# Expert layers: the down products with the activations as stationary operand, output bias by a one-hot product

### Which function is being tuned?

```python
# gated experts
h = jnp.einsum('td,edh->eth', xf, W0) + b0[:, None, :]
g = jax.nn.silu(jnp.einsum('td,edh->eth', xf, W1) + b1[:, None, :])
y = jnp.einsum('eth,ehd->etd', h * g, W2) + b2[:, None, :]
out = jnp.einsum('te,etd->td', combine.reshape(n * s, NUM_EXPERTS), y)
...
# MLP experts
for e in range(n_exp):
    h = jax.nn.gelu(flat @ W1[e] + b1[e], approximate=False)
    out = out + combine[:, e:e + 1] * (h @ W2[e] + b2[e])
```

### What does the change do?

The down product now takes the hidden chunk as stationary and the weights as moving operand, so that its sum has tokens in partitions. ScalarE's eviction and TensorE's output transpose are gone; VectorE copies the sum as it is. The bias is a product of its own that opens the sum: a one-hot column over the 8 experts, broadcast to 128 tokens, with the 8 rows of output biases. Those rows are made in the first stage, from two loads of single elements, two transposes and a ScalarE copy; the one-hot is made by VectorE in each stage's routing.

```diff
--- before.py
+++ after.py
@@ -149,7 +149,7 @@
         TRS = banks[6:8]
         TR = TRS[0]
         YD = [banks[4][:, 0:TS], banks[5][:, 0:TS]]
-        XT, YO = banks[6][:, 0:TS], banks[7][:, 0:TS]
+        XT = banks[6][:, 0:TS]
         OFFS, TOTS, TABLE = banks[4][:, 0:E], banks[4][:, E:2 * E], banks[4][:, 64:64 + NA]
 
 
@@ -178,8 +178,12 @@
         over = sb("over", [P, E], I32)
         room = sb("room", [P, E])
         upto = sb("upto", [P, E])
-        te_cmp = sb("te_cmp", [1, NTILE, E])
-        te_f = sb("te_f", [1, NTILE])
+        te_cmp = sb("te_cmp", [E, NTILE, E])
+        te_f = sb("te_f", [E, NTILE])
+        tile_is = sb("tile_is", [E, NTILE])
+        expert_at = sb("expert_at", [E, 1])
+        b2_cols = sb("b2_cols", [P, 2, E])
+        b2_rows = sb("b2_rows", [E, 2, D])
         te_i = sb("te_i", [1, NTILE], I32)
         pos = sb("pos", [P, 2, NT])
         pos_i = sb("pos_i", [P, 2 * NT], I32)
@@ -204,11 +208,11 @@
             with ExitStack() as place:
                 return [place.enter_context(nc.sbuf_tensor(n, s, d)) for n, s, d in tensors]
 
-        xm_tok, xT_sb, wt, eq_a, oh_a, oh_b, xg, xt, act_ring, hid, yt, yo, y_in, sh_tok, mix_w, cv_w = shared_place(
+        xm_tok, xT_sb, wt, eq_a, oh_a, oh_b, xg, xt, act_ring, hid, yo, y_in, sh_tok, mix_w, cv_w = shared_place(
             ("xm_tok", [P, NT, D], F32), ("xT_sb", [P, NBLK, BC], F32), ("weights", [P, WSLOTS, GLU_COLS], F32),
             ("eq_a", [P, 2 * NT, NA], F32), ("oh_a", [P, 2 * NT, NA], R32), ("oh_b", [P, 2 * NT, P], R32),
             ("xg", [P, XSLOTS, D], F32), ("xt", [P, 2, TS], F32), ("act_ring", [P, 4, TS], F32),
-            ("hid", [P, 4, TS], F32), ("yt", [P, 2, TS], F32), ("yo", [P, NTILE, D], F32),
+            ("hid", [P, 4, TS], F32), ("yo", [P, NTILE, D], F32),
             ("y_in", [P, 2, NT, D], F32), ("sh_tok", [P, NT, D], F32),
             ("mix_w", [P, 2, 1024], F32), ("cv_w", [P, 512], F32))
         xa_h, xa_l, win_h, win_l, q_sb, k_sb, v_sb, y_sb, scores, probs, probsT, rowmax, rowsum, rowinv, wo_T = shared_place(
@@ -301,7 +305,7 @@
             slot = j % WSLOTS
             pack = glu_pack if m.gated else mlp_pack
             if j >= WSLOTS:
-                sp.wait_ge(sem(st + "_ysb"), st.at("_ysb", j - WSLOTS + 1))
+                sp.wait_ge(sem(st + "_dn"), st.at("_dn", HC * (j - WSLOTS + 1)))
             e = sp.value_load(te_i[0:1, j:j + 1], min_val=0, max_val=E - 1)
             sp.dma_start(wt[:, slot, 0:m.cols], pack[:, bass.ds(e * m.cols, m.cols)]).then_inc(
                 sem(st + f"_w_in{slot}"), 16)
@@ -382,6 +386,10 @@
 
             for b in range(NBLK):
                 enter(b)
+            if n == 0:
+                act.wait_ge(sem("b2_turned"), 1)
+                act.activation(b2_rows[:, :, :], banks[0][0:E, 0:2 * D].rearrange("e (i d) -> e i d", i=2),
+                               ACT.Copy).then_inc(sem("b2_set"), 1)
             act.wait_ge(sem(st + "_gap"), st.at("_gap", 1))
             act.activation(tanh_gap[:, :], gap[:, :], ACT.Tanh, scale=0.5).then_inc(sem(st + "_tanh"), 1)
             if not m.gated:
@@ -410,13 +418,6 @@
                                bias=wt[:, j % WSLOTS, m.bias_act + c:m.bias_act + c + 1]).then_inc(
                     sem(st + ("_act" if m.gated else "_hid")), 1)
 
-            def tile_out(j):
-                act.wait_ge(sem(st + "_dn"), st.at("_dn", HC * (j + 1)))
-                if j >= 2:
-                    act.wait_ge(sem(st + "_yT"), st.at("_yT", j - 1))
-                act.activation(yt[:, j % 2, :], YD[j % 2], ACT.Identity,
-                               bias=wt[:, j % WSLOTS, m.bias_out:m.bias_out + 1]).then_inc(sem(st + "_ysb"), 1)
-
             tile_in(0)
             for j in range(NTILE):
                 chunk(j, 0)
@@ -424,10 +425,7 @@
                 if j + 1 < NTILE:
                     tile_in(j + 1)
                 chunk(j, 2)
-                if j:
-                    tile_out(j - 1)
                 chunk(j, 3)
-            tile_out(NTILE - 1)
 
 
         def moe_pe(pe, n, st, m):
@@ -457,6 +455,11 @@
                     enter(b + 1)
                 ins = gates(b)
             ins.then_inc(sem(st + "_logits"), 1)
+            if n == 0:
+                pe.wait_ge(sem("b2_in"), 32)
+                for i in range(2):
+                    ins = nc.tensor.transpose(banks[0][0:E, i * D:(i + 1) * D], b2_cols[:, i, :], ident[:, :])
+                ins.then_inc(sem("b2_turned"), 1)
             if not m.gated:
                 for b in range(NBLK):
                     nc.tensor.matmul(banks[b][:, :], ones_sq[0:1, :], shared_row[0:1, :], start=True, stop=False)
@@ -486,6 +489,8 @@
             def up(j, c):
                 k, slot = HC * j + c, j % WSLOTS
                 if c == 0:
+                    if n == 0 and j == 0:
+                        pe.wait_ge(sem("b2_set"), 1)
                     pe.wait_ge(sem(st + "_xt"), st.at("_xt", j + 1))
                     pe.wait_ge(sem(st + f"_w_in{slot}"), st.at(f"_w_in{slot}", 16 * (j // WSLOTS + 1)))
                 if k >= 4:
@@ -502,17 +507,14 @@
             def down(k):
                 j, c = k // HC, k % HC
                 pe.wait_ge(sem(st + "_hid"), st.at("_hid", k + 1))
-                if c == 0 and j >= 2:
-                    pe.wait_ge(sem(st + "_ysb"), st.at("_ysb", j - 1))
+                if c == 0:
+                    if j >= 2:
+                        pe.wait_ge(sem(st + "_yo"), st.at("_yo", j - 1))
+                    nc.tensor.matmul(YD[j % 2], tile_is[:, j:j + 1].broadcast_to([E, TS]), b2_rows[:, int(not m.gated), :],
+                                     start=True, stop=False)
                 o = m.ups * 512 + c * P
-                nc.tensor.matmul(YD[j % 2], wt[:, j % WSLOTS, o:o + P], hid[:, k % 4, :],
-                                 start=c == 0, stop=c == HC - 1).then_inc(sem(st + "_dn"), 1)
-
-            def tile_out(j):
-                pe.wait_ge(sem(st + "_ysb"), st.at("_ysb", j + 1))
-                if j:
-                    pe.wait_ge(sem(st + "_yo"), st.at("_yo", j))
-                nc.tensor.transpose(YO, yt[:, j % 2, :], ident[:, :]).then_inc(sem(st + "_yT"), 1)
+                nc.tensor.matmul(YD[j % 2], hid[:, k % 4, :], wt[:, j % WSLOTS, o:o + P],
+                                 start=False, stop=c == HC - 1).then_inc(sem(st + "_dn"), 1)
 
             tile_in(0)
             for j in range(NTILE):
@@ -521,14 +523,10 @@
                     k = HC * j + c - LAG
                     if k >= 0:
                         down(k)
-                    if c == 0 and j >= 2:
-                        tile_out(j - 2)
                     if c == 1 and j + 1 < NTILE:
                         tile_in(j + 1)
-            tile_out(NTILE - 2)
             for k in range(HC * NTILE - LAG, HC * NTILE):
                 down(k)
-            tile_out(NTILE - 1)
 
 
         def moe_dve(v, n, st, m):
@@ -586,14 +584,15 @@
             link(nc.vector.tensor_scalar(over[:, :], over[:, :], -TS, None, ALU.bitwise_and))
             link(nc.vector.tensor_tensor_scan(upto[:, :], ones_sq[:, 0:E], over[:, :], 0.0, ALU.mult, ALU.add))
             link(nc.vector.tensor_tensor(room[:, :], upto[:, :], over[:, :], ALU.subtract))
-            grid = [1, NTILE, E]
-            nc.vector.tensor_tensor(te_cmp[0:1, :, :], tile_at[0:1, 0:NTILE].unsqueeze(2).broadcast_to(grid),
-                                    upto[0:1, :].unsqueeze(1).broadcast_to(grid), ALU.is_ge)
+            grid = [E, NTILE, E]
+            nc.vector.tensor_tensor(te_cmp[:, :, :], tile_at[0:E, 0:NTILE].unsqueeze(2).broadcast_to(grid),
+                                    upto[0:E, :].unsqueeze(1).broadcast_to(grid), ALU.is_ge)
             link(nc.vector.tensor_tensor(room[:, :], OFFS, room[:, :], ALU.add))
-            nc.vector.tensor_reduce(te_f[0:1, :], te_cmp[0:1, :, :], AX.X, ALU.add)
+            nc.vector.tensor_reduce(te_f[:, :], te_cmp[:, :, :], AX.X, ALU.add)
             link(nc.vector.tensor_tensor(rank[:, :, :], rank[:, :, :], room[:, :].unsqueeze(2).broadcast_to(wide),
                                          ALU.add))
             nc.vector.tensor_scalar_min(te_i[0:1, :], te_f[0:1, :], E - 1.0).then_inc(sem(st + "_te"), 1)
+            nc.vector.tensor_scalar(tile_is[:, :], te_f[:, :], E - 1.0, expert_at[:, :], ALU.min, ALU.is_equal)
             for k in range(2):
                 ins = nc.vector.tensor_tensor(place[:, k, :, :], chosen[:, k, :, :], rank[:, :, :], ALU.mult)
             link(ins)
@@ -640,17 +639,16 @@
                     act_ring[:, k % 4, :], ALU.add, ALU.mult).then_inc(sem(st + "_hid"), 1)
 
             def tile_out(j):
-                v.wait_ge(sem(st + "_yT"), st.at("_yT", j + 1))
-                nc.vector.tensor_copy(yo[:, j, :], YO).then_inc(sem(st + "_yo"), 1)
+                v.wait_ge(sem(st + "_dn"), st.at("_dn", HC * (j + 1)))
+                nc.vector.tensor_copy(yo[:, j, :], YD[j % 2]).then_inc(sem(st + "_yo"), 1)
 
```

(12 more changed lines are left out.)

### What does the profiler show before the change?

The page is one execution under the profiler, slowest core; times in us unless marked ns, Lnnn a source line. Parts: engine busy times, 40 slices in busy tenths (PEclk is TensorE's granted clock), DMA queues, the critical chain, the costliest instruction groups (busy, mean ns, idle before and its releaser), DMA issues.

```text
span 1112.3 us, 17701 instructions
## 1 busy us (share of the span) xinstructions
PE 807.1 (73%) x5436; PEld 705.4 (63%) x5436; DVE 551.3 (50%) x1640; ACT 492.6 (44%) x1315; POOL 473.4 (43%) x484
## 2 busy tenths in 40 slices
PE   1489994678787978659999295988146987789840
PEld 1489993457666666449999265988023555589740
DVE  4735555564635455464555545211579834521117
ACT  0056662245443453206666122877018632168730
POOL 2266652623422312206675213777364311077751
PEclk9999997589898999858999755999568987579985
DMA  3369994000000000046999223987300001259852
GB/s 112 120 197 319 311 312 120 0 1 1 1 1 1 1 1 1 25 156 200 320 323 296 79 67 113 292 261 238 83 0 1 1 1 39 95 158 310 252 150 61
DMA packets 64124, 139.57 MB, mean 125 GB/s; under 512 B 10010, under 2 KB 39075, under 8 KB 64032
## 3 DMA queue, kind: packets, MB, share of 16 engines
q1 hardware_dynamic: 54048, 119.80, 33.5%
q0 software_dynamic: 9984, 18.65, 6.0%
HBM read 124.77 MB, written 15.47 MB: 126 GB/s over the span
## 4 chain that ended last, share of the span: by engine, by line
PE 49%; DVE 24%; POOL 10%; issue 8%; DMA 6%; ACT 2%; SPq 1%; POOLq 0%; DVEq 0%; ACTq 0%
PE bank L499 8%; PE bank L508 8%; PE bank L496 6%; POOL y_rows L342 4%; DMA xg<-xn_rows,gidx 3%; POOL xg L335 3%; PE bank L923 3%; PE bank L933 3%; PE bank L899 2%; DVE stats L279 2%; PE bank L447 2%; DVE k_sb L998 2%; DVE oh_b L610 2%; DVE sh_tok L662 2%; DMA y_in<-y_rows 2%
## 5 line engine op out<-in xcount | busy, mean ns | idle before, releaser
L499 PE MATMUL bank<-xt,weights 128*128 128x128 f32 x1248 | 247.7, 282 | 3.9 <-issue 3.1
L508 PE MATMUL bank<-hid,weights 128*128 128x128 f32 x1248 | 243.4, 278 | 0.0
L335 POOL DMA_INDIRECT xg<-xn_rows,gidx x156 | 153.0, 980 | 196.1 <-DVE gidx L616 129.9
L499 PEld LDWEIGHTS bank<-xt,weights 128*128 128x128 f32 x1248 | 196.2, 199 | 5.3 <-issue 3.8
L508 PEld LDWEIGHTS bank<-hid,weights 128*128 128x128 f32 x1248 | 192.2, 195 | 0.4 <-DVE hid L637 0.4
L342 POOL DMA_INDIRECT y_rows<-yo,sidx x156 | 157.4, 1009 | 70.7 <-issue 43.4
L637 DVE SCALAR_TENSOR_TENSOR hid<-bank,weights,act_ring 128x128 f32<-128x128 f32 x312 | 109.5, 351 | 114.5 <-ACT act_ring L409 114.0
L409 ACT ACTIVATE act_ring<-bank,weights 128x128 f32<-128x128 f32 x312 | 114.7, 368 | 74.2 <-DVE hid L637 43.0
L644 DVE COPY yo<-bank 128x128 f32<-128x128 f32 x156 | 44.7, 287 | 165.1 <-PE bank L515 165.1
L409 ACT ACTIVATE hid<-bank,weights 128x128 f32<-128x128 f32 x312 | 114.6, 368 | 24.8 <-PE bank L499 22.0
L267 POOL TENSOR_TENSOR rstd<-var_eps,neghalf 128x4 f32<-128x4 f32 x32 | 34.0, 1061 | 212.6 <-DVE var_eps L284 212.6
(11 more groups left out here) (226 smaller groups left out, 1562.9 us busy)
## 6 DMA issues: line engine op xcount, KB each, us to landing
weights<-glu_pack SPq DMA_DIRECT2D x78, 772.5 KB
weights<-mlp_pack SPq DMA_DIRECT2D x78, 514.5 KB
y_in<-y_rows SPq DMA_DIRECT2D x32, 256.0 KB, 5.3
xn_rows<-xm_tok SPq DMA_DIRECT2D x16, 256.0 KB, 2.2
xg<-xn_rows,gidx POOLq DMA_INDIRECT x156
y_rows<-yo,sidx POOLq DMA_INDIRECT x156
x_tok<-x_in SPq DMA_DIRECT2D x4, 256.0 KB, 3.8
out<-x_tok SPq DMA_DIRECT2D x4, 256.0 KB, 2.3
```

Of the source, the lines that this page charges most:

```text
L335: pool.indirect_dma_start(out=xg[:, slot, :], out_offset=None, in_=xn_dram.ap()[:, :], in_offset=bass.IndirectOffsetOnAxis(ap=gidx[:, j:j ...
L499: nc.tensor.matmul(banks[k % 4][:, 0:TS], wt[:, slot, o:o + P], xt[:, j % 2, :], start=True, stop=True).then_inc(sem(st + "_up"), 1)
L508: nc.tensor.matmul(YD[j % 2], wt[:, j % WSLOTS, o:o + P], hid[:, k % 4, :], start=c == 0, stop=c == HC - 1).then_inc(sem(st + "_dn"), 1)
```

### How long did it take before?

| what | us |
|---|---|
| median of 3 runs (lowest, highest) | 1109.59 (1109.31, 1114.59) |
| the profiled execution: its time, its span | 1114.04, 1112.3 |
| TensorE busy | 807.1 (73%) |
| VectorE busy | 551.3 (50%) |
| ScalarE busy | 492.6 (44%) |
| GpSimd busy | 473.4 (43%) |
| up products of all expert stages, the second operand (L499), busy | 247.7 |
| down products (L508), busy | 243.4 |
| output transposes (L515), 156, busy | 43.1 |
| output evictions on ScalarE (L417), 156, busy | 56.3 |
| gathers (L335) and scatters (L342), mean of one | 0.98 and 1.01 |

### Faster or slower?

Run time went up by 4.8%.

The kernel got slower: 1162.13 us against 1109.45 us (medians of 10 runs each), a ratio of 1.0477 with a 95% interval of 1.044 to 1.0515. The profiled executions have spans of 1160.0 and 1112.3 us. The forecast was +11 us; the medians differ by +52.7. (The profiled execution before was one of 1114.04 us, 4.6 above its median, so the spans differ by less than the medians, by 47.7.)

What follows compares the result with a forecast made beforehand. TensorE was taken to bound the two gated expert stages and GpSimd the two MLP stages. The terms 8.7 - 1.6 + 4 gave +11 us, so 1120.5 us, range 1113 to 1128.

Steps and rivals of the forecast that it cites:

- The bias product's price: Gated stages: one transpose pass removed, two bias-product passes added, +0.11 us a tile, 39 tiles, two stages: +8.7 us.
- The MLP stages: Both MLP expert stages: GpSimd limits at about 2.6 us a tile, the extra 0.11 us fits TensorE's idle time: 0.
- The end of the gated stages: Last tile of each gated stage goes straight from its products to VectorE, saving 0.79 us: -1.6 us for two.
- The start: Kernel start: two loads of 1,024 single elements go ahead of the last load VectorE awaits: +4 us, from 1 to 9.
- The swap of the operands: Down products of the expert stages: swapping operands leaves their number and size alone; no time term of its own.
- Relieving ScalarE: MLP stages: removing ScalarE's eviction per tile buys nothing: 0.
- The strongest way to the other side: Bias product costs no more than the transpose, loads hide, shorter hand-overs trim four stage ends: 1106 us; chance of faster 0.06.

### Why was the prediction wrong?

The direction was right, the size was not: +11 us was forecast, to 1120.5, and +52.7 us came, to 1162.13. The main cause is that the bias product has only 8 rows among products of 128 rows. Its weight load and that of the product behind it start together with their products, where others start 0.11 us ahead, and TensorE loses 0.38 us a tile. All of it reaches the kernel's time in the 78 tiles of the gated stages; in the 78 of the MLP stages it comes to 10 us. With the same product padded by zeros to 128 rows the kernel took 1123.55 us, and the profiled span fell from 1160.0 to 1122.2: 37.8 of the 47.7 us by which the spans before and after differ. Of the 49.3 us by which the four expert stages grew, the padding took back 40.5.

1. **The bias product's price (the step that failed).** The prediction took the transpose's one pass away and added two passes for the product, "though it has only eight rows": +0.11 us a gated tile, +8.7 us in all (78 times 0.11 is 8.6). It put what the low row count does to the neighbours at nothing. The tile went from 2.90 to 3.40 us, +0.50. Of that, 0.11 is the forecast term, and it stands: with 128 or 72 rows the tile takes 3.01 us, and with no bias product 2.79. The other 0.38 us is the change of row count and back (1.05 us across the product, where three ordinary distances are 0.67). That it is the change, and not the product, was shown by issuing the 8-row product twice in a row: the second cost only 0.22 us. That it isn't the broadcast operand was shown by a plain 8 x 128 operand, with the same 3.4 us a tile. At 64 rows the tile still takes 3.40 us. The gated stages grew by 39.2 us where 7.1 was forecast; padding to 128 rows took 30.3 of it back. 8 and 64 rows pay, 72 and 128 don't. The runs show later starts and weight loads that come late; why the price ends between 64 and 72 rows they don't show.

2. **The MLP stages (wrong as a consequence).** The prediction had GpSimd's 2.6 us a tile as their limit and put the change at 0, as TensorE had 2.0 us of work. It now has 2.50, still less than 2.6, and yet the stages grew by 4.7 and 5.4 us. GpSimd nearly kept its pace: from first to last gather the second MLP stage takes 88.3 us, and 87.6 before. But TensorE falls behind at the start of the stage. GpSimd makes most of the first ten gathers 1.25 us apart, as no scatter stands between them yet, and TensorE takes 2.50 us a tile; and it has half its clock for the first tiles (granted 0.50 from 1018 to 1024 us and 0.62 to 1030; before, 0.50 from 976 to 982 and 0.73 to 988). Its transpose of the tenth tile starts 14.5 us after that tile's gather, where it was 11.2 us in the kernel before. There TensorE then caught up by 0.6 us a tile, and the last copy of a sum came 9.7 us behind the last gather's start (1063.15 to 1072.83); now it gains 0.1 us a tile and that copy comes 16.6 us behind (1106.07 to 1122.65). What that costs is less, as ten scatters stand behind the last gather on GpSimd's queue (the scatter that follows a gather there is that of nine tiles earlier, and not of three, as the text ahead of the prediction has it). Before, they ran 1.29 us apart and the last one started 12.9 us behind that gather; now it waits for its sum and starts 17.6 us behind it. With 128 rows TensorE has 2.12 us a tile, and the stages take 100.6 us again, so the forecast 0 is right for the product that was forecast.

3. **The end of the gated stages (too large).** The prediction took off 0.79 us for each, as the last sum goes straight to VectorE. The copy does come sooner (0.04 us behind the end of the last products, which was 0.83), but the last scatter stands in GpSimd's queue 1.29 us behind the one before it. It starts 1.51 us after the last copy now (200.98 to 202.49), and started 1.06 us after it before (178.77 to 179.83). This gives back 0.45 of the 0.79 us a stage.

4. **The start (about half of its estimate).** +4 us was the author's estimate for the two loads of single elements, worked out from no row; VectorE starts at 16.61 us in place of 14.64, +2.0 us, and at 15.69 to 16.58 us in the six other kernels that keep the loads. None was run without them.

5. **What was right.** The swap of the operands is free: with the bias product left out, a gated tile takes 0.11 us less than before the change, the transpose's one pass. Relieving ScalarE bought nothing. The strongest way to the other side, a bias product that costs no more than a transpose, doesn't happen even with 128 rows (3.01 against 2.90 us a tile). With 128 rows the whole change costs 11.9 us (1123.55 against 1111.66), close to the +11 of the forecast, but by luck in part: the gated stages are 8.9 us longer where 7.1 was forecast, and the start is 1.5 us later where 4 was.

Left open: in the run with the plain operand the MLP stages took 110 us in place of 105 to 106, with TensorE at half its clock for longer at their start; one run doesn't tell chance from cause.

### What carries over to other kernels?

Where TensorE runs back to back, price a small product by what stands beside it: one 8-row product a tile among 128-row ones cost 0.60 us, not 0.22 (f32, 128 columns, at full clock). Zero rows up to the height of its neighbours made it ordinary (0.22 us from start to start); 72 rows were enough, 64 were not. And when the engine that limits a stage gets company close to its pace (2.50 beside 2.60 us), a lead that the first one took at the start of the stage may not be made up by its end: here the two stages grew by 4.7 and 5.4 us.

### What did the hardware show that was not expected?

- Around a single 8-row or 64-row f32 product the starts were 0.32, 0.41 and 0.32 us apart, and 0.22 around one of 72 or 128 rows. Its own weight load was no longer: 184 ns on average at 8 rows and 186 at 64, against 194 at 72 and 195 at 128.
- The profile calls TensorE busy through these gaps (131.00 of 131 us). The idle time shows at the weight loads, 19.3 us ahead of those of the bias product and 19.2 us ahead of those of the down products.
- Two loads of 1,024 single elements each (issued from 6.46 to 7.90 us in the kernel after, landed 2.8 and 3.2 us behind their issue) went ahead of the last loads that VectorE waits for, and it started 1.1 to 2.0 us later in the seven kernels that have them (15.69 to 16.61 us, and 14.64 in the one trace without). That they are the cause of all of it is likely, not shown.
